# Two elementwise steps of the FP4 activation quantizer moved from VectorE to GpSimd and ScalarE

## The edit

Only the calls that quantize activations in the FP4 block change: the multiplication of the slice by the reciprocal block scale (`y`) is issued on GpSimd, and the absolute value (`u`) on ScalarE as an activation. The other 15 or so operations of the quantizer stay on VectorE, and all buffers, sizes and the order of emission stay. The weight quantizer keeps the defaults.

```diff
-def emit_quant_fp4(p, x_ap, xkey, out_ap, outkey, scr, kb, nblk, blk=16):
+def emit_quant_fp4(p, x_ap, xkey, out_ap, outkey, scr, kb, nblk, blk=16,
+                   abs_eng="vector", y_eng="vector"):
...
-    p.op("vector", lambda e: e.tensor_tensor(yg, xg, rb, ALU.mult),
+    p.op(y_eng, lambda e: e.tensor_tensor(yg, xg, rb, ALU.mult),
          ins=xkey + [kb + "rs"], outs=[kb + "y"])
-    p.op("vector", lambda e: e.scalar_tensor_tensor(
-        out=u[:, 0:W], in0=y[:, 0:W], scalar=-1.0, in1=y[:, 0:W],
-        op0=ALU.mult, op1=ALU.max),
-         ins=[kb + "y"], outs=[kb + "u"])
+    if abs_eng == "scalar":
+        p.op("scalar", lambda e: e.activation(out=u[:, 0:W], in_=y[:, 0:W],
+                                              func=AF.Abs),
+             ins=[kb + "y"], outs=[kb + "u"])
+    else:
+        p.op("vector", lambda e: e.scalar_tensor_tensor(
+            out=u[:, 0:W], in0=y[:, 0:W], scalar=-1.0, in1=y[:, 0:W],
+            op0=ALU.mult, op1=ALU.max),
+             ins=[kb + "y"], outs=[kb + "u"])
...
@@ in front
-                           scr, "qs", 32)
+                           scr, "qs", 32, abs_eng="scalar", y_eng="gpsimd")
...
@@ in back_mid
-                           (i1 - i0) // 16)
+                           (i1 - i0) // 16, abs_eng="scalar", y_eng="gpsimd")
```

## The computation

```python
BLOCK = 16
_GRID = [0.0, 0.5, 1.0, 1.5, 2.0, 3.0, 4.0, 6.0]
_MID = [0.25, 0.75, 1.25, 1.75, 2.5, 3.5, 5.0]

def fp4_quant_dequant(x):
    xb = x.reshape(shape[:-1] + (shape[-1] // BLOCK, BLOCK))
    scale = jnp.max(jnp.abs(xb), axis=-1, keepdims=True) / 6.0
    scale = jnp.maximum(scale, jnp.float32(1e-12))
    xn = xb / scale
    idx = jnp.searchsorted(_MID, jnp.abs(xn))
    q = _GRID[idx] * jnp.sign(xn) * scale
    return q.reshape(shape)

def fp4_linear(x, w):
    return jnp.einsum('bsk,nk->bsn', fp4_quant_dequant(x), fp4_quant_dequant(w))

gate = fp4_linear(x, w_gate)      # H = 1024, I = 2816
y = fp4_linear(x, w_up)
h = jax.nn.silu(gate) * y
return fp4_linear(h, w_down)

x = x + _L1_ffn_ref(_layernorm(x, axis=-1), L1_ffn_w_gate, L1_ffn_w_up, L1_ffn_w_down)
```

## The kernel as it stood

| | before |
|---|---|
| time, median of 3 (lowest to highest) | 7317.18 us (7310.39 to 7318.74) |
| profiled execution: its time / its span | 7312.63 us / 7311.1 us |
| busy PE / PEld | 2783.2 us (38%) / 931.1 us (13%) |
| busy DVE (VectorE) | 4740.8 us (65%) |
| busy ACT (ScalarE) | 2108.8 us (29%) |
| busy POOL (GpSimd) | 180.8 us (2%) |
| share of DVE in the chain that ended last | 55% |
| mean granted TensorE clock of the cores | 0.642 to 0.646 |

### Its profile

One profiled execution on the slowest core, in us unless ns is written; L12 is line 12 of the kernel. 1 busy time (PEld: TensorE's weight loads), 2 busy tenths in 40 slices (PEclk: granted clock), 3 DMA queues, 4 the chain that ended last, 5 costly groups with the idle time before them and its releaser, 6 DMA issues.

```text
span 7311.1 us, 51910 instructions; the slowest of 8 cores (7295.4 to 7311.1 us)
## 1 busy us (share of the span) xinstructions
PE 2783.2 (38%) x9802; PEld 931.1 (13%) x9802; DVE 4740.8 (65%) x8174; ACT 2108.8 (29%) x2970; POOL 180.8 (2%) x193
## 2 busy tenths in 40 slices
PE   2545444455450111257323434412203343333335
PEld 0111111111110000022101111100001111111112
DVE  3555555555526777538888888884327676767777
ACT  2244544445410011117333434422201111111111
POOL 0000000000000000000000000000000000000000
PEclk9755555565575555568666767756656666666667
DMA  3000000000031011121111111111150000000000
GB/s 77 7 7 6 2 7 7 7 3 2 3 89 43 28 35 35 55 44 39 36 33 36 36 35 29 29 29 53 46 112 0 12 6 12 10 8 12 6 12 9
DMA packets 194787, 192.26 MB, mean 26 GB/s; under 512 B 120627, under 2 KB 156467, under 8 KB 194355
## 3 DMA queue, kind: packets, MB, share of 16 engines
q1 hardware_dynamic: 77332, 144.37, 6.2%
q0 software_dynamic: 39904, 25.18, 2.3%
q10 hardware_dynamic: 77248, 19.40, 1.4%
HBM read 133.35 MB, written 52.95 MB: 25 GB/s over the span
## 4 chain that ended last, share of the span: by engine, by line
DVE 55%; PE 13%; issue 11%; ACT 11%; DMA 6%; DVEq 2%; ACTq 2%; POOL 1%; SPq 0%; POOLq 0%
DVE f_qs_a L238 4%; DVE f_pw_a L238 4%; ACT a_ebf L823 4%; PE a_po L837 3%; DVE a_msk L820 3%; PE a_psW L804 2%; PE a_po L842 2%; DVEq L128 2%; PE a_pq L724 2%; ACTq L558 2%; DVE f_qs_u L230 1%; DMA f_xt<-xs 1%; DVE f_pw_y L228 1%; DVE f_pw_u L230 1%; DVE f_pw_b L253 1%
## 5 line engine op out<-in xcount | busy, mean ns | idle before, releaser
L820 DVE TENSOR_TENSOR a_msk<-a_psW,a_emask 128x1024 f32<-128x1024 f32 x512 | 624.0, 1224 | 431.7 <-PE a_psW L808 378.7
L837 PE MATMUL a_po<-a_ebf,a_v_all 128*65 128x512 bf16 x1024 | 503.2, 491 | 943.6 <-ACT a_ebf L823 789.3
L823 ACT ACTIVATE a_ebf<-a_msk 128x1024 bf16<-128x1024 f32 x512 | 540.9, 1057 | 581.7 <-DVE a_msk L820 360.3
L827 ACT ACTIVATE a_ebf<-a_psW 128x1024 bf16<-128x1024 f32 x512 | 512.0, 1022 | 112.5 <-PE a_psW L808 97.5
L842 PE MATMUL a_po<-a_ebf,a_v_all 128*65 128x512 bf16 x1024 | 512.0, 500 | 0.0
L804 PE MATMUL a_psW<-a_qp,a_kp 64*128 64x512 bf16 x1024 | 503.3, 504 | 15.6 <-ACT a_kp L770 11.5
L808 PE MATMUL a_psW<-a_qp,a_kp 64*128 64x512 bf16 x1024 | 503.9, 504 | 0.0
L1221 PE MATMUL f_ptr<-f_eye,f_xqb 128*128 128x128 bf16 x128 | 30.6, 265 | 855.7 <-DVE f_xqb L264 834.8
L888 PE MATMUL a_pq<-a_dbf,a_ones 1*64 1x512 bf16 x64 | 38.5, 602 | 765.3 <-ACT a_dbf L879 765.3
L238 DVE SCALAR_TENSOR_TENSOR f_qs_a<-f_qs_u,f_qs_a 128x512 f32<-128x512 f32 (+1 forms) x384 | 298.8, 778 | 40.6 <-DVE f_qs_a L234 0.5
L238 DVE SCALAR_TENSOR_TENSOR f_pw_a<-f_pw_u,f_pw_a 128x512 f32<-128x512 f32 (+1 forms) x456 | 283.6, 622 | 49.9 <-DVE f_pw_a L238 1.8
(11 more groups left out here) (196 smaller groups left out, 6114.2 us busy)
## 6 DMA issues: line engine op xcount, KB each, us to landing
xs<-a_xtw SPq DMA_DIRECT2D x32, 512.0 KB, 2.6
f_xt<-xs SPq DMA_DIRECT2D x32, 512.0 KB, 3.9
f_pw_wch<-f_wg SPq DMA_DIRECT2D x44, 256.0 KB, 2.7
f_pw_wch<-f_wu SPq DMA_DIRECT2D x44, 256.0 KB, 2.7
f_pw_wch<-f_wd SPq DMA_DIRECT2D x64, 176.0 KB, 2.4
a_xt<-x SPq DMA_DIRECT2D x16, 512.0 KB, 3.9
a_xtw<-x SPq DMA_DIRECT2D x16, 512.0 KB, 3.6
f_xtw<-xs POOLq DMA_DIRECT2D x16, 512.0 KB, 3.6
```

The costliest lines, as they stand in the source:

```text
L820: p.op("vector", lambda e, m3=m3, p3=p3, e3=e3: e.tensor_tensor(m3, p3, e3, ALU.mult), ins=[kA, kB, "emask0", "emask1"], outs=[f"mskp{par}"])
L823: p.op("scalar", lambda e, esl=esl: e.activation(out=ebf[:, esl], in_=msk[:, esl], func=AF.Exp), ins=[f"mskp{par}"], outs=[ek])
L827: p.op("scalar", lambda e, psx=psx, esl=esl: e.activation(out=ebf[:, esl], in_=psx[:], func=AF.Exp, scale=np.float32(0.125)), ins=[kA, kB] ...
L837: p.op("tensor", lambda e, kc=kc, eo=eo, vb=vb: e.matmul(po0[0:65, :], v_all[:, vb: vb + 65], ebf[:, eo: eo + 512], start=(kc == 0), stop= ...
```

## Forecast, written ahead of the run

The prediction took VectorE to bound the FP4 block. To 7317 us it added 59 us for longer slices and 238 us for copies queued behind the last slice's absolute value: 7614 us, range 7550 to 7680.

## Measured

Run time went up by 4.1%.

The changed kernel takes 7613.42 us (median of 8 runs, 7599.09 to 7643.38) against 7316.53 us before (7310.11 to 7323.02, 8 runs): ratio 1.0408, 95% interval 1.0392 to 1.0424. It is 4% slower, some 298 us by the ratio.

A forecast was written before the change was run, and what follows sets the result against it.

The forecast's parts named there:

- VectorE bounds the block, and the moved steps stay in the middle of a dependent chain: FP4 block: VectorE sets the time; two 0.69 us steps leave it, but its next instruction needs their result.
- the relay: Each slice: GpSimd multiply 1.26 us, ScalarE activation 0.60 us and handoffs, 2.1 us before VectorE continues, against 1.60 us before.
- Each full slice becomes 0.5 us longer, 59 us in all: Quantizer slices: 2.1 us replaces 1.60 us; 7.5 slices per tile give 3.7 us, over 16 tiles 59 us.
- The copies start behind the last absolute value; 15.9 us per tile, 238 us: Tile end: ScalarE's 22 copies wait for the next tile's last slice; 22.9 us replaces 7.1 us, for 15 tiles.
- The sum of 7614 us: Whole kernel: 7317 us before plus 59 us for slices and 238 us for copies; slower given 0.96.
- Handoffs hidden and VectorE's time simply saved, 7125 us: Opposite case, FP4 slices: handoffs and copies hidden, 1.60 us saved per slice, 192 us back; faster given 0.03.

## Looking back

### Why the prediction was right

**The main cause.** The last slice's absolute value of tile t+1 stands in ScalarE's in-order instruction stream ahead of the 22 copies of tile t. It can run only when VectorE has come to the last slice, so the copies and the down product behind them lost the slices that used to cover them: before, the copies began 23.2 us ahead of VectorE's threshold steps on the last slice (6243.66 to 6266.87), now 0.2 us ahead of them (6372.29 to 6372.49). With both steps moved but the copies issued earlier the kernel was 0.84% slower than before instead of 4.08%: the difference, 3.24% of 7317 us, is 237 us, which is what the place of the copies costs (some 17 us either way, estimated from the two intervals). The same early copies without any move left the time as it was (ratio 0.9999). With only the absolute value moved the loss was 3.13%, with only the multiply 0.53%.

**"VectorE bounds the block, and the moved steps stay in the middle of a dependent chain": right.** VectorE's busy time fell by 177.5 us over the kernel and none of it came off the time. It waited 258.6 us for the relay's result (126 slices, 2.0 us each), where it had spent about 220 us on the two steps and the gaps around them.

**"Each full slice becomes 0.5 us longer, 59 us in all": right in kind, too high.** The working gave 1.26 + 0.60 + 0.20 = 2.06 us against 1.60 us, 0.46 us, and was rounded up. In a slice with no gate multiply of GpSimd beside it the span from the reciprocal's end to the next VectorE step went from 1.70 to 2.14 us, 0.44 us longer. The pieces differ from those assumed: the GpSimd multiply took 1.06 us and not 1.26 us, and the handoffs were 0.15, 0.20 and 0.10 us and not 0.10 us each. Over all 128 slices the relay cost 39 us and not 59 us: VectorE's gaps there are now 262.8 us (258.6 us in the 126 slices that the wait view counts), and before the two steps took 181.9 us and the gaps around them 41.6 us. Some 13 us of the 181.9 us were there because GpSimd's gate multiply had lengthened absolute values beside it. The run with both moves and early copies, 0.84% or 61 us slower, agrees only in total; some 32 us of that is a new wait for late gate products, which comes with its order of emission.

**"The copies start behind the last absolute value; 15.9 us per tile, 238 us": right.** The copies took 9.79 us before the down product could start, the down product 12.30 us; from VectorE's first step behind that absolute value (6372.49) to the end of the second add (6395.25) it was 22.8 us, against 22.9 us foretold and 7.1 us before. The waits before the adds rose from 13.8 to 253.6 us, by 240 us. About 6 us of that belongs to the last tile (20.2 against 13.8 us), whose copies start later because TensorE is still at the down product of the tile before; the other 15 tiles have 233 us, 15.6 us each.

**The sum of 7614 us beside a measured 7613.42 us: the closeness is luck.** The sum had 20 us too much for the relay and 5 us too much for the 15 tiles. It had nothing for the last tile (6 us), for the longer threshold steps and gate waits (11 us net, below) and for a block that began 8 us later in the trace of the changed kernel, behind a part of the program that the change does not touch. Too much and too little cancel, 25 us each. What was foreseen is the two mechanisms and the size of the larger one, within 3%.

**"Handoffs hidden and VectorE's time simply saved, 7125 us": did not come.** For that VectorE would need other work to do during the relay. All slices share one set of scratch tiles and VectorE's instructions are in slice order, so there was none. A kernel with a second set and interleaved slices was not tried.

**Does GpSimd disturb VectorE?** It does, but it did before as well. Kernel before, a slice in which the gate multiply of GpSimd runs beside a VectorE step, and a later one in which it does not, timeline:

```profile
6204.19 1.27 POOL L1263 TENSOR_TENSOR f_gs<-f_upe,f_gs 128x512 f32<-128x512 f32 x1 [2.19 <-ACT f_upe L1259]
...
6204.44 1.57 DVE L230 SCALAR_TENSOR_TENSOR f_qs_u<-f_qs_y 128x512 f32<-128x512 f32 x1
...
6217.84 0.69 DVE L230 SCALAR_TENSOR_TENSOR f_qs_u<-f_qs_y 128x512 f32<-128x512 f32 x1
```

L230, the absolute value, takes 0.69 us alone and 1.57 us beside it. The moved multiply ran while VectorE was waiting and disturbed nothing. The gate multiply of the next slice now meets other steps. Groups of the threshold steps, kernel before and then changed kernel (busy us, mean ns):

```profile
L238 DVE SCALAR_TENSOR_TENSOR f_qs_a<-f_qs_u,f_qs_a 128x512 f32<-128x512 f32 x378 | 294.7, 780 | 40.0 <-DVE f_qs_a L234 0.5 <-DVE f_qs_a L238 0.5
```

```profile
L244 DVE SCALAR_TENSOR_TENSOR f_qs_a<-f_qs_u,f_qs_a 128x512 f32<-128x512 f32 (+1 forms) x380 | 311.0, 818 | 40.9 <-DVE f_qs_a L240 0.9 <-DVE f_qs_a L244 0.9
```

At 38 ns more on each of 384 steps that is 15 us; L240 got 9 us shorter (51.6 against 60.8 us). With the multiply alone moved the gate multiply met the absolute value on VectorE instead, which took 1197 ns in the mean and not 762 ns (153.2 against 97.5 us), while the threshold steps fell to 661 ns (253.8 us): the collisions moved from one step to another and cost about the same. The Trainium skill, GPSIMD Engine Reference, section Key points, says that GpSimd shares its SBUF interfaces with VectorE and contends with instructions that have two SBUF inputs or run in a two-port mode; the rows agree for a step with two inputs, at 0.88 us more for one 1.27 us multiply.

**No table switch.** The FP4 block of the changed kernel holds one table load, as before:

```profile
L1252 ACT ACT_TABLE_LOAD x1 | 1.3, 1283 | 3.2 <-PE f_pg L1245 3.2
```

By the Trainium skill, ScalarE: Activation LUTs, section Table sets, the absolute value is in every set; the single load beside 128 absolute values and 96 Silu activations agrees. Nothing in the prediction stood for this, and it would have failed had each change of function cost 1.28 us.

**The balance of VectorE in the FP4 block**, from its groups in the two traces: all idle time before the adds +238 us (15.4 to 253.6 us); the relay +39 us (262.8 us of gaps against 223.5 us of steps and gaps); threshold steps +15 us, waits for the gate product +7 us, L240 -9 us, small ones -2 us. Together +288 us; the block began 8 us later (5443.2 against 5435.2 us), which makes 296 us beside the 296.9 us between the two spans. The traces of the six kernels begin the block between 5431 and 5444 us, so the 8 us need not be an effect of the change.

By the ratios the two moves alone cost 229 us (absolute value) and 39 us (multiply), 268 us in sum, both together 298 us. Some 12 us of that difference is seen in the slices: on top of the moved absolute value the multiply adds 160 us of waiting and frees 98 us, 62 us net, where alone it nets 49 us. The rest, some 18 us, is of the size of the intervals (12 us each way for each ratio) and stays open.

### What to carry to other kernels

Before a step is moved to an idle engine, look at what stands behind it in that engine's instruction stream: a step that waits for the late, busy engine holds back all that is queued after it, however idle the engine is on the page. Here that cost 237 of 298 us, and issuing the same copies a few slices earlier took it back. A step moved out of the middle of a dependent chain frees the busy engine only if that engine has something else to issue meanwhile; otherwise compare the whole relay (here 2.14 us) with what it replaces (1.70 us), handoffs included. A forecast that comes out to the microsecond is still to be taken apart term by term: here one term was too high by half and three were missing.

### What was not expected of the hardware

The GpSimd multiply by a broadcast block scale took 1.06 us for 128x512 float32, less than the 1.26 us of its multiply of two full tiles of that size. The page GPSIMD Engine Reference of the Trainium skill, section Engine selection, puts two-input elementwise work at about twice VectorE's time; here it was 1.26 to 0.69 us with full tiles, 1.8 times, and 1.06 to 0.69 us with the broadcast, 1.5 times.

A single-input VectorE step is lengthened by GpSimd too. In the kernel with both moves and early copies, timeline, the sign step L265, which takes 0.42 us alone:

```profile
6396.45 1.42 POOL L1269 TENSOR_TENSOR f_gs<-f_upe,f_gs 128x512 f32<-128x512 f32 x1 [7.31 <-ACT f_upe L1265]
6396.67 1.49 DVE L265 TENSOR_SCALAR f_qs_u<-f_qs_y 128x512 f32<-128x512 f32 x1
```

The step ends 0.29 us after the GpSimd multiply (6398.16 against 6397.87), which is less than the 0.42 us it takes alone, and the absolute value in the rows further up ends 0.55 us after its multiply, less than its 0.69 us. So in both rows VectorE's step did most of its work once GpSimd had finished. No run here shows whether the sign step, with its one input, ran in a two-port mode.
